# Gathering each block of 128 edges once into a ring of 64 slots, in the second layer of a graph network

## The edit

Cut into blocks of 128 edges (1612 of them, with padding 1616), each block is gathered once into a ring of 64 slots. A step is now a pair (block of 128 edges, destination tile), 1664 steps with padding; TensorE reads the step's block number from a table into a register, waits until that block has arrived, and takes its rows from slot `chunk % 64`. SyncE turns the arrivals of eight semaphores into one running count. VectorE evacuates after every step. The tables are rebuilt for this: the source indices now come by one direct load of a transposed array, the destinations of 13 x 128 steps by 13 indirect DMAs, and a table of block numbers is added. In the first layer the column of ones is written once by memset, stands first in each head, and the matmul with the constant row is gone.

```diff
-KT1 = KT // 2
-CH1 = KT1 * P
-NC1 = EP // CH1
-ROUNDS1 = -(-(NC1 + NT) // 8)
-BL1 = -(-(8 * ROUNDS1 + 8) // P)
+NC1 = EP // P
+GC1 = -(-NC1 // 16) * 16
+BL1 = -(-(NC1 + NT) // P)
+ST1 = BL1 * P
+SLOTS1 = 64
+BACK1 = NT - 1
...
# first layer, projection
-                                pe.matmul(psR[:, (p + u) % 2, 0:ROWG + H], ones[0:1, :], unit[:, :], start=True, stop=False)
                                 for f in range(2):
-                                    ins = pe.matmul(psR[:, (p + u) % 2, 0:ROWG + H], hT[:, u, f, :], w0[:, f, :],
-                                                    start=False, stop=(f == 1))
+                                    ins = pe.matmul(psR[:, (p + u) % 2, 0:ROW + H], hT[:, u, f, :], w0[:, f, :],
+                                                    start=(f == 0), stop=(f == 1))
...
# stage of the tables
-                    for q, e1 in enumerate((0, CH1 - 1)):
-                        sp.dma_start(ends[0:1, q, :], dst1[:, e1:e1 + 1].rearrange("c e -> e c"),
-                                     allow_slow_non_contiguous=True).then_inc(ends_loaded, 16)
+                    sp.dma_start(ends[:, :, :], io["dst_ends"].rearrange("(o q) c -> o q c", o=1)).then_inc(ends_loaded, 16)
+                    sp.dma_start(src_cols.bitcast(I32), io["src_cols"]).then_inc(ends_loaded, 16)
...
                     for b in range(BL1):
-                        for of, to in ((src1, srcg), (dst1, dstg)):
-                            pool.indirect_dma_start(to[:, b, :], None, of,
-                                                    bass.IndirectOffsetOnAxis(cidx[:, b:b + 1], 0)).then_inc(chunk_got, 16)
+                        pool.indirect_dma_start(dstg[:, b, :], None, dst1,
+                                                bass.IndirectOffsetOnAxis(cidx[:, b:b + 1], 0)).then_inc(chunk_got, 16)
...
# second layer, edge loop
                 @block.gpsimd
                 def _(pool):
-                    with pool.Fori(0, ROUNDS1) as q:
+                    def round_(q, first, n):
+                        for u in range(n):
+                            if u % 8 == 0:
+                                pool.wait_ge(m["idx_ready1"], ONE + q * 8 + u // 8 + 1)
+                            if not first or u >= 8:
+                                pool.wait_ge(m["arrived1"], ONE + q * SLOTS1 + u - 7)
+                            if not first:
+                                pool.wait_ge(m["main1_done"], ONE + q * SLOTS1 + u - SLOTS1 + BACK1 + 1)
+                            pool.sem_inc(m["slots_free"], 1)
+                            pool.indirect_dma_start(ring1[:, u, :], None, row1_d,
+                                                    bass.IndirectOffsetOnAxis(idx1[:, u // 8 % 2, u % 8:u % 8 + 1], 0)
+                                                    ).then_inc(gathered1[u % 8], 16)
+
+                    round_(0, True, SLOTS1)
+                    with pool.Fori(1, GC1 // SLOTS1) as q:
+                        round_(q, False, SLOTS1)
+                    round_(GC1 // SLOTS1, False, GC1 % SLOTS1)
+
+                @block.sync
+                def _(sp):
+                    with sp.Fori(0, GC1 // 8) as q:
                         for u in range(8):
-
-                            pool.wait_ge(m["idx_ready1"], ONE + q * 8 + u + 1)
-                            pool.sem_inc(m["released1"], 1)
-                            for t in range(KT1):
-                                pool.indirect_dma_start(ring1[:, u, t, :], None, row1_d,
-                                                        bass.IndirectOffsetOnAxis(idx1[:, u, t:t + 1], 0)).then_inc(gathered1[u], 16)
+                            sp.wait_ge(gathered1[u], q * 16 + 16)
+                            sp.sem_inc(m["arrived1"], 1)
 
                 @block.scalar
                 def _(act):
-                    def stage(j, u):
-                        act.copy(idx1[:, u, :], src_tbl1[:, dyn(j, 1), :].rearrange("p a t -> p (a t)")).then_inc(m["idx_ready1"], 1)
...
+                    def stage(g, half):
+                        act.copy(idx1[:, half, :], src_cols[:, dyn(g * 8, 8)]).then_inc(m["idx_ready1"], 1)
+
+                    for half in range(2):
+                        stage(half, half)
+                    with act.Fori(1, GC1 // 16) as pair:
+                        for half in range(2):
+                            act.wait_ge(m["arrived1"], ONE + (pair * 2 + half - 1) * 8)
+                            act.sem_inc(m["step_seen"], 1)
+                            stage(pair * 2 + half, half)
 
                 @block.vector
                 def _(dve):
...
-                    def select(j, p):
-                        for t in range(KT1):
-                            ins = dve.tensor_scalar(sel1[:, p, t, :], iota[:, :], dst_tbl1[:, dyn(j, 1), t], None, ALU.is_equal)
-                        ins.then_inc(m["sel_ready1"], 1)
...
+                    def select(k, u):
+                        dve.tensor_scalar(sel1[:, u, :], iota[:, :], dst_tbl1[:, dyn(k, 1)], None, ALU.is_equal
+                                          ).then_inc(m["sel_ready1"], 1)
+
+                    def evacuate(k, u):
+                        tile = dve.value_load(tile_row1[0:1, dyn(k, 1)], min_val=0, max_val=NT)
+                        dve.wait_ge(m["main1_done"], ONE + k + 1)
+                        dve.wait_ge(m["evac1_done"], ONE + k)
+                        to = acc[:, dyn(tile, 1), :].rearrange("p a r -> p (a r)")
+                        dve.tensor_tensor(to, to, psAcc[:, u % 4, 0:ROW], ALU.add).then_inc(m["evac1_done"], 1)
+
+                    for u in range(8):
+                        select(u, u)
+                    with dve.Fori(0, ST1 // 8 - 1) as q:
                         for u in range(8):
...
+                            evacuate(q * 8 + u, u)
+                            select(q * 8 + u + 8, u)
 
                 @block.tensor
                 def _(pe):
-                    with pe.Fori(0, ROUNDS1) as q:
+                    def step(k, u):
+                        chunk = pe.value_load(chunk_row1[0:1, dyn(k, 1)], min_val=0, max_val=NC1 - 1)
+                        pe.wait_ge(m["sel_ready1"], ONE + k + 1)
+                        if not isinstance(k, int) or k >= 4:
+                            pe.wait_ge(m["evac1_done"], ONE + k - 3)
+                        pe.wait_ge(m["arrived1"], chunk + ONE + 1)
+                        pe.matmul(psAcc[:, u % 4, 0:ROW], sel1[:, u, :], ring1[:, dyn(chunk % SLOTS1, 1), :].rearrange("p a r -> p (a r)"),
+                                  start=True, stop=True).then_inc(m["main1_done"], 1)
+
+                    for u in range(8):
+                        step(u, u)
+                    with pe.Fori(1, ST1 // 8) as q:
                         for u in range(8):
...
+                            step(q * 8 + u, u)
```

More of the change, by code:

```diff
@@ L164, in build @@
         grp = lambda d: d.rearrange("(g t p) f -> g p t f", t=G, p=P)
+        in_heads = lambda rows: rows.rearrange("p t (h f) -> p t h f", h=H)
         with ExitStack() as c:
@@ L257, in _ @@
                     dve.memset(ablk[:, :, :], 0.0).then_inc(ablk_zero, 1)
[L258 to L261, removed]
+                    by_head = lambda c: w0[:, c, 0:ROW].rearrange("p (h f) -> p h f", h=H)
+                    for p in range(2):
+                        dve.memset(in_heads(rg[:, p, :, :])[:, :, :, 0], 1.0).then_inc(w0_ready, 1)
                     dve.wait_ge(w_loaded, ONE + 160)
@@ L1013, in build @@
         gathered = [sem(f"gathered{u}", start=0) for u in range(4)]
-        heads = lambda rows: rows.rearrange("p t (h f) -> p t h f", h=H)
         class Gat:
@@ L1373, in build @@
             yrow = sb("yrow", [P, 2, G, D], F32, c)
-            HC = NC1 // 2
+            HC = NC1 // 4
+            WIN = P + BACK1
             ends = sb("ends1", [1, 2, NC1], I32, c)
-            tf = sb("tf1", [1, 2, NC1], F32, c)
-            cnt = sb("cnt1", [1, 4, NC1], F32, c)
-            onesrow = sb("onesrow1", [1, NC1], F32, c)
+            tf = ends.bitcast(F32)
+            cnt = sb("cnt1", [1, 2, NC1], F32, c)
             iv = sb("iv1", [P, 2, NC1], F32, c)
-            iota_c = sb("iota_c1", [P, NC1], F32, c)
-            junk = sb("junk1", [P, NC1], F32, c)
+            iota_w = sb("iota_w", [P, WIN], F32, c)
+            junk = sb("junk1", [P, WIN], F32, c)
             kcol = sb("kcol1", [P, BL1], F32, c)
+            cw = sb("cw1", [P, BL1], F32, c)
             ck = sb("ck1", [P, BL1], F32, c)
@@ L1387, in build @@
             i128 = sb("i128_1", [P, BL1], F32, c)
[L1388 to L1392, removed]
+            dstg = sb("dstg1", [P, BL1, P], I32, c)
+            dstf = sb("dstf1", [P, BL1, P], F32, c)
+            first = lambda b: max(0, b * P - BACK1)
+            many = lambda b: min(NC1, (b + 1) * P) - first(b)
             psO = ps("psO", [P, 2, 512], F32, c)
             psI = ps("psI", [P, 4, 512], F32, c)
```

(92 more changed lines are left out.)

58 lines of the change are left out of this document (23 added, 35 removed).

## The program it belongs to

```python
# first layer (attention part; a Mamba branch, a gate and a feed-forward follow)
proj = (x @ gat_w.T).reshape(n, NH, FOUT)                 # NH = 4, FOUT = 64
s_src, s_tgt = jnp.sum(proj * gat_a_src, -1), jnp.sum(proj * gat_a_tgt, -1)
e = jax.nn.leaky_relu(s_src[src] + s_tgt[tgt], 0.2)
exp_e = jnp.exp(e - jnp.max(e))
denom = jax.ops.segment_sum(exp_e, tgt, num_segments=n)
attn = exp_e / (denom[tgt] + 1e-16)
agg = jax.ops.segment_sum(proj[src] * attn[:, :, None], tgt, num_segments=n)
...
# second layer
h = (x @ W).reshape(n, heads, d)                           # 4 heads of 64
h_src = h[src]
scores = jnp.einsum('ehd,hd->eh', _leaky_relu(h_src), a_src) + jnp.einsum('ehd,hd->eh', _leaky_relu(h[dst]), a_dst)
w = jax.nn.softmax(scores, axis=0)
out = jax.ops.segment_sum(h_src * w[:, :, None], dst, num_segments=n)
return out.reshape(n, heads * d) + b
```

## The kernel as it stood

| | |
|---|---|
| median of 3 runs | 6461.47 us (6458.0 to 6466.37) |
| profiled execution, own time | 6460.89 us |
| its span | 6459.1 us |
| mean granted TensorE clock | 0.791 |
| busy, share of the span | PE 69%, PEld 43%, DVE 60%, ACT 41%, POOL 55% |
| HBM traffic | 565.79 MB read, 77.40 MB written |

### Its profile

The page is one execution under the profiler, slowest core; times in us unless marked ns, Lnnn a source line. Parts: engine busy times, 40 slices in busy tenths (PEclk is TensorE's granted clock), DMA queues, the critical chain, the costliest instruction groups (busy, mean ns, idle before and its releaser), DMA issues. The chain is left out here.

```text
span 6459.1 us, 102794 instructions
## 1 busy us (share of the span) xinstructions
PE 4486.5 (69%) x20673; PEld 2789.2 (43%) x20674; DVE 3873.3 (60%) x9327; ACT 2654.6 (41%) x6604; POOL 3535.0 (55%) x3652
## 2 busy tenths in 40 slices
PE   6691066688788888888886466647777777777774
PEld 3371022444444444444454355534444444444442
DVE  2398667688888888888885577543333333333334
ACT  2106745677777777777774355500000000000000
POOL 0000200777777777777774111057777777777774
PEclk9955578899999999999998788866666566666665
DMA  2101123444444444444434211133333333333334
GB/s 84 59 0 64 54 91 108 127 119 120 119 120 120 119 120 120 120 120 120 119 109 136 60 46 40 40 112 106 106 106 107 107 107 107 106 106 106 107 107 142
DMA packets 299566, 644.08 MB, mean 100 GB/s; under 512 B 69222, under 2 KB 180083, under 8 KB 299379
## 3 DMA queue, kind: packets, MB, share of 16 engines
q0 software_dynamic: 175168, 489.84, 27.7%
q1 hardware_dynamic: 124339, 153.61, 7.3%
HBM read 565.79 MB, written 77.40 MB: 100 GB/s over the span
## 5 line engine op out<-in xcount | busy, mean ns | idle before, releaser
L1038 POOL DMA_INDIRECT ring<-row_d,idx_stage x1812 | 1762.8, 973 | 889.3 <-issue 497.2
L2016 POOL DMA_INDIRECT ring<-row_d,idx_stage x1712 | 1619.1, 946 | 682.2 <-issue 510.8
L2065 PE MATMUL psAcc<-ring,sel 128*128 128x260 f32 x3424 | 1569.9, 607 | 603.0 <-issue 277.2
L2065 PEld LDWEIGHTS psAcc<-ring,sel 128*128 128x128 f32 x3424 | 904.7, 291 | 1267.6 <-issue 725.6
L2051 DVE TENSOR_TENSOR acc<-acc,psAcc 128x260 f32 x856 | 364.1, 425 | 1375.6 <-PE psAcc L2065 1374.5
L1148 PE MATMUL psAcc<-wrow,sel 128*128 128x260 f32 x3616 | 1003.9, 400 | 0.1
L2022 ACT COPY idx_stage<-src_tbl 128x2 uint32 (+1 forms) x856 | 163.8, 192 | 1986.5 <-PE psAcc L2065 1960.9
L1148 PEld LDWEIGHTS psAcc<-wrow,sel 128*128 128x128 f32 x3616 | 628.8, 191 | 233.8 <-DVE wrow L1135 144.0
L1135 DVE TENSOR_TENSOR wrow<-ring,psW 128x780 f32<-128x780 f32 (+2 forms) x900 | 620.0, 689 | 0.0
L1356 PE MATMUL psY<-hc,ident 128*128 128x448 f32 x896 | 459.7, 595 | 225.7 <-DVE hc L1301 225.5
L1048 ACT ACTIVATE square<-iota_b,dst_tbl 128x128 bf16<-128x128 bf16 x1820 | 580.8, 392 | 0.0
(11 more groups left out here) (336 smaller groups left out, 6119.6 us busy)
## 6 DMA issues: line engine op xcount, KB each, us to landing
ring<-row_d,idx_stage POOLq DMA_INDIRECT x3524, 2.8
xg<-in_x SPq DMA_DIRECT2D x14, 896.0 KB, 6.1
row_d<-rg SPq DMA_DIRECT2D x7, 924.0 KB, 5.0
row_d<-acc SPq DMA_DIRECT2D x7, 910.0 KB, 6.8
h_d<-hg SPq DMA_DIRECT2D x7, 896.0 KB, 8.4
keys<-key_d SPq DMA_DIRECT2D x1, 6272.0 KB, 18.4
xs<-hs_d SPq DMA_DIRECT2D x14, 448.0 KB, 5.0
sz_d<-sz SPq DMA_DIRECT2D x14, 448.0 KB, 5.4
```

What stands on the lines that cost most here:

```text
L1038: pool.indirect_dma_start(ring[:, u, t, :], None, row0_d, bass.IndirectOffsetOnAxis(idx_stage[:, u, t:t + 1], 0)).then_inc(gathered[u], 16)
L2016: pool.indirect_dma_start(ring1[:, u, t, :], None, row1_d, bass.IndirectOffsetOnAxis(idx1[:, u, t:t + 1], 0)).then_inc(gathered1[u], 16)
L2065: ins = pe.matmul(psAcc[:, p, 0:ROW], sel1[:, p, t, :], ring1[:, u, t, :], start=(t == 0), stop=(t == KT1 - 1))
```

## A guess before measuring

The prediction took GpSimd's gathers, one every 1.25 us, to bound the second layer's edge loop. It summed 6461 - 120 (gathers) + 10 (slower gathers) - 10 (projection and tables) to about 6341 us, predicting 6340 us, range 6270 to 6450 us.

## Measured

New time over old: 0.9827, so faster.

The changed kernel takes 6348.15 us (median of 4 runs, 6342.96 to 6351.06) against 6459.74 us for the kernel before in the same comparison. The ratio is 0.9827, with a 95% interval of 0.9815 to 0.9839. The profiled execution took 6351.06 us, its span 6349.3 us.

The account below looks back on a forecast made before the run.

Parts of the forecast that it names:

- 120 us from 96 gathers fewer: Second layer's edge loop: 1616 gathers instead of 1712, 96 x 1.25 = 120 us saved, all on the path.
- Step 1: Second layer's edge loop: GpSimd sets the pace, one gather every 1.25 us, 1712 gathers about 2140 us.
- Step 2: Second layer's edge loop: TensorE has 1.21 us for each of 1664 steps, against about 1.03 us of matrix work.
- The strongest way to the other side: Edge loop: TensorE's read, remainder and register wait unhidden, 0.30 us; 1.33 us a step, kernel about 6525 us; slower 0.15.
- VectorE needs 0.73 of 1.21 us: Second layer's edge loop: evacuation 0.43 us plus one selection about 0.30 us, 0.73 us of each 1.21 us step.
- Step 3: Second layer's edge loop: twice as many evacuations slow the gathers, 44 us at worst, counted as 10 us.
- Step 4: Outside the edge loop: first projection's dropped ones-row matmul and the rebuilt tables gain 10 us together.

## Looking back

### Why the forecast time was right and its reasons mostly were not

**The main cause.** The kernel is 110 us faster because the first projection lost a matmul that contracts over a single row. That matmul had held TensorE at the slow one (1.2 GHz) of its two levels for the whole stage. The stage's matmuls took 654 ns before and 386 ns after, and the stage went from about 210 to about 102 us. With a single-row matmul of zeros put back alone the kernel took 6457.12 us, a ratio of 0.9995 to the kernel before; with the same matmul over all 128 rows it took 6372.75 us. Streams of 392 matmul passes that differ in nothing else took TensorE 180 us in the first case and 92 us in the second.

**The forecast of 6340 us** stood in the main on 120 us from 96 gathers fewer, and gave the projection and the tables together 10 us. Measured were 6348 us, with 6 us from the edge loop and 108 us from the projection. Two errors of about 100 us cancelled, so that the number came out right by luck.

**Step 1, "GpSimd sets the pace of the edge loop": right before the change, wrong after it.** Before, a gather started every 1.25 us and 1712 of them made 2140 us. When the block number was no longer read on TensorE and its loop was lengthened from 8 to 64 steps, with all 1616 gathers in place, the loop took 2013 us, close to 1616 x 1.25 = 2020 us. So the arithmetic on the gathers was right. In the changed kernel it did not decide: with 1552 of the 1616 gathers left out, the loop still took 2122 us.

**Step 2, "TensorE needs 1.03 us of the 1.21 us that a step has": the step that failed.** The matrix work was read from the trace rightly, but a step on TensorE is now a read from a table, a remainder, waits on register values and a matmul whose operand's address lies in a register. The forecast sum had no term for it. These instructions run while the matmul of the step before runs (one weight load starts at 5302.36 us, and the table load for the next step at 5302.5 us), but they take longer than it, and so they set the pace: 1.28 us a step on the mean against the 1.21 us that the gathers allow. Some steps of the changed kernel ran while the fast level was granted, and they show it best (start us, length us, engine, instruction, [idle before <-what ended it]):

```profile
4577.30 0.70 PE L2081 MATMUL psAcc<-ring,sel 128*128 x2 [0.51 <-DVE sel L2054]
...
4578.52 0.70 PE L2081 MATMUL psAcc<-ring,sel 128*128 x2 [0.52 <-SPq L2033]
...
4579.76 0.70 PE L2081 MATMUL psAcc<-ring,sel 128*128 x2 [0.54 <-SPq L2033]
```

and the same kernel at the slow level, by its weight loads:

```profile
5301.14 0.50 PEld L2081 LDWEIGHTS psAcc<-ring,sel 128*128 128x128 f32 x2 [0.75 <-issue]
...
5302.36 0.50 PEld L2081 LDWEIGHTS psAcc<-ring,sel 128*128 128x128 f32 x2 [0.72 <-issue]
...
5303.58 0.50 PEld L2081 LDWEIGHTS psAcc<-ring,sel 128*128 128x128 f32 x2 [0.72 <-issue]
...
5306.04 0.50 PEld L2081 LDWEIGHTS psAcc<-ring,sel 128*128 128x128 f32 x2 [0.71 <-issue]
5307.68 0.50 PEld L2081 LDWEIGHTS psAcc<-ring,sel 128*128 128x128 f32 x2 [1.14 <-issue]
```

The steps lie 1.22 to 1.24 us apart at either level. Faster matmuls only make the idle time longer. What is constant is the queue; the releasers named in the first rows do not set the pace, for with 1552 gathers left out the steps came just as slowly, and VectorE selects up to eight steps ahead. At every eighth step the branch back is added (1.64 us in the last two rows), which brings the mean to 1.28 us and the loop to 1664 x 1.28 = 2130 us. The last gather starts at 6211 us and the last matmul at 6289 us: the 78 us between them are some 60 steps that TensorE still had to do. The Trainium skill ("TensorE: Matmul & The Clock Gate", section "Wait — 56ns, not 53.3ns?") states that TensorE's sequencer runs at 1.2 GHz whatever the array does; the steps at either level agree.

**The strongest way to the other side that the prediction named** was that the read, the remainder and the wait come behind the matmul, 0.30 us on top of 1.03 us of matrix work, with 15 in 100 for slower. It named the right work, but the times do not add: the queue's instructions take 1.22 us of their own, 1.28 us with the branch, and the matmul is hidden under them. That 1.28 us is close to the 1.33 us which it gave for a step is again chance. Had nothing happened in the projection, the kernel would have been within measurement of the kernel before, which is what the run with the single-row matmul put back shows (0.9995).

**Which part of the queue's work it is.** By the queue's records in the changed kernel the read of the block number takes about 0.75 of the 1.22 us. With the number still read and waited for but the slot fixed by the place in the loop, and with most gathers left out, TensorE's steps came 1.05 us apart where it caught up, so the remainder and the address in a register are worth about 0.16 us. The mean step of that kernel, 1.14 us, is VectorE's pace, the same as with nothing read at all.

**"VectorE needs 0.73 of 1.21 us": true of its instructions, not of its queue.** VectorE reads a table too, and its steps came 1.12 us apart with one addition (0.42 us) and one selection (0.28 us), 1.14 us on the mean of a run with few gathers. It was the next limit, close below 1.21 us.

**Step 3, the slowing of the gathers by a busier VectorE, "I count 10 us":** one gather took 948 ns after against 946 ns before. There was no such cost to be seen.

**Step 4, the dropped matmul "lies outside the loop", 10 us together with the tables:** this is the term that was mis-sized by a factor of ten. The prediction rests on no row of that stage. Its rows show that TensorE was busy for 182 of 211 us there, so that it was the stage's limit and any matmul taken from it would count, and that a 268-column pass took 654 ns, where a 260-column pass of the same kind took 382 ns at its fastest in the edge loop. That difference could have been read beforehand; that taking the single-row matmul away would lift the level could not.

### What to carry to other kernels

A matmul over a single row can cost far more than its own time: look at whether the neighbours' durations are those of the slow or of the fast level, and replace it by a memset or give it all rows. When a change moves an index from the loop counter into data, count the instructions of the queue per step (read, waits, remainder, branch) as a track of its own beside the matrix or vector work: the longer of the two sets the pace. And when leaving a piece of work out changes nothing, check whether another engine's pace hides it before calling it cheap. After a result that fits the forecast, still split it by stages: here the right sum came from a wrong stage.

### What the runs showed of the hardware that was not expected

- With a matmul over one of 128 rows among every three of the first projection, TensorE was busy for 85% of the stage (180 of 211 us), no pass of the projection itself was shorter than 647 ns, and the granted clock was 0.50 (1.2 GHz) in the second half, where it was busy for 92 of 105 us. With that matmul over 128 rows it was granted 0.86 on the mean while busy for 74% (92 of 124 us). The Trainium skill ("TensorE: Matmul & The Clock Gate", section "What's actually happening") ties the level to how busy TensorE has been; the two runs show that a stream with single-row matmuls in it did not raise it although TensorE was the busier one.
- The granted clock of the kernel before reads 1.00 in that stage, although its matmuls took 654 ns, the time of the slow level. The Trainium skill warns ("TensorE: Matmul & The Clock Gate", section "Seeing it yourself") that these records can be unreliable. The trace agrees, and here the durations decide.

```profile
34.00:245.00 211.00, 182.03 (x392) 104.06 (x392) 41.86 (x157) 47.21 (x153) 0.00 (x0) 1.00 0.25 79
```

- A table read into a register, with the instructions around it, took about 0.75 us of TensorE's queue, of which the load itself is recorded with 0.30 us; a remainder and a row address in a register took about 0.16 us. A step of all of it took 1.22 us whether TensorE was granted the slow or the fast level.

```profile
L2076 PEldq TENSOR_LOAD <-chunk_row x1664: 296/302/319, 4150.2 to 6287.7; - x185
```

- The branch back of TensorE's loop lengthened the step in which it fell from 1.22 to 1.64 us.

- VectorE's own queue makes a floor of about 1.12 to 1.14 us for a step with one read of a table, one addition to a tile chosen by register (0.42 us) and one selection (0.28 us).
